# VectorE reordered over two lanes, and taking over the rounding of the query and key parts, in a causal attention stage

**Profiler page.** How to read it: one execution, slowest core, us unless ns; L and a number is a source line. 1 busy time by engine, 2 the same in 40 slices (tenths; PEclk the granted TensorE clock), 3 DMA queues, 4 the chain that set the end, 5 groups by cost and what they waited for, 6 DMA issues and landing times.

```text
span 423.8 us, 9034 instructions; the slowest of 8 cores (420.7 to 423.8 us)
## 1 busy us (share of the span) xinstructions
PE 383.0 (90%) x2868; PEld 283.0 (67%) x2868; DVE 248.0 (59%) x985; ACT 267.1 (63%) x692; POOL 196.2 (46%) x315
## 2 busy tenths in 40 slices
PE   1599998999999999999899757999999999996996
PEld 1466665566656655666788735887787877864885
DVE  1866744543554445430358776877686776834684
ACT  1368987988888888884036432676575675662364
POOL 1623433433343434441000339999799798640000
PEclk9999999999999999999999996999999999998699
DMA  7710000000000000000000028203000000000001
GB/s 168 208 39 2 0 2 2 1 2 0 2 2 1 3 2 0 2 1 2 2 0 2 1 57 183 61 23 79 2 3 2 1 3 1 2 2 2 1 2 50
DMA packets 10990, 9.68 MB, mean 23 GB/s; under 512 B 2336, under 2 KB 8384, under 8 KB 10944
## 3 DMA queue, kind: packets, MB, share of 16 engines
q1 hardware_dynamic: 9600, 8.25, 8.0%
q10 hardware_dynamic: 1344, 0.85, 0.8%
HBM read 4.38 MB, written 0.52 MB: 12 GB/s over the span
## 4 chain that ended last, share of the span: by engine, by line
PE 72%; DVE 7%; ACT 7%; issue 6%; POOL 5%; DMA 2%; SPq 0%; DVEq 0%; POOLq 0%; ACTq 0%
PE R L1192 13%; PE O L1078 9%; PE R L1181 7%; PE R L1113 7%; PE O L1156 7%; PE R L1098 7%; ACT units L555 4%; PE O L970 3%; PE O L1143 3%; PE O L972 2%; PE O L971 2%; POOL units L419 2%; DMA tokens<-in 2%; PE O L1008 2%; PE R L970 2%
## 5 line engine op out<-in xcount | busy, mean ns | idle before, releaser
L419 POOL TENSOR_SCALAR units<-units,inverse_sum 128x128 f32<-128x128 f32 (+3 forms) x128 | 67.8, 535 | 107.7 <-DVE inverse_sum L816 107.7
L825 DVE CUSTOM_DVE_ANT_0 units<-R,causal 128x128 f32<-128x128 f32 (+3 forms) x128 | 61.3, 480 | 82.0 <-issue 71.2
L582 ACT ACTIVATE probs_t<-R 128x512 f32<-128x512 f32 x128 | 75.5, 600 | 51.9 <-PE R L1192 46.4
L879 DVE CUSTOM_DVE_ANT_0 units<-R,decay 128x512 f32<-128x512 f32 x128 | 85.6, 691 | 34.8 <-issue 29.7
L428 POOL TENSOR_SCALAR units<-units,max_b 128x512 f32<-128x512 f32 x128 | 87.7, 703 | 16.0 <-DVE max_b L879 15.7
L1192 PE MATMUL R<-ident,units 128*128 128x128 f32 x512 | 77.7, 275 | 1.8 <-DVE max_b L879 1.4
L555 ACT ACTIVATE units<-units,neg_max 128x128 f32<-128x128 f32 (+3 forms) x128 | 72.9, 570 | 5.0 <-DVE neg_max L825 5.0
L1192 PEld LDWEIGHTS R<-ident,units 128*128 128x128 f32 x512 | 63.2, 142 | 12.6 <-issue 4.4
L1181 PE MATMUL R<-k_pad,parts 128*128 128x512 f32 x128 | 62.2, 493 | 4.3 <-POOL k_pad L409 4.3
L547 ACT ACTIVATE probs_t<-R 128x128 f32<-128x128 f32 (+3 forms) x128 | 55.7, 440 | 4.3 <-PE R L1113 4.3
L1113 PE MATMUL R<-ident,units 128*128 128x128 f32 x320 | 53.8, 288 | 4.8 <-POOL units L419 2.7
(11 more groups left out here) (135 smaller groups left out, 557.9 us busy)
## 6 DMA issues: line engine op xcount, KB each, us to landing
parts<-heads_a SPq DMA_DIRECT2D x32, 128.0 KB, 2.4
heads_a<-in SPq DMA_DIRECT2D x2, 512.0 KB, 9.2
tokens<-in SPq DMA_DIRECT2D x2, 256.0 KB, 6.8
probs_t<-in ACTq DMA_DIRECT2D x2, 256.0 KB, 6.7
probs_t<-in SPq DMA_DIRECT2D x2, 256.0 KB, 9.4
wo_sb<-in SPq DMA_DIRECT2D x1, 512.0 KB, 10.6
out<-tokens SPq DMA_DIRECT2D x4, 128.0 KB, 1.9
decay<-in SPq DMA_DIRECT2D x1, 448.0 KB, 6.7
```

What stands on the lines that cost most here:

```text
L419: nc.gpsimd.tensor_scalar(probs_a[l][:, m % P_SLOTS[A], 0:cols], probs_a[l][:, m % P_SLOTS[A], 0:cols], inverse_sum[l][:, m:m + 1], 1.0, A ...
L582: nc.scalar.activation(probs_tb[l][:, t // 2 % PT_SLOTS_B, :, P * (i % 2):P * (i % 2) + P], turned_bank(l, B, t)[:, :].rearrange("p (j q) ...
L825: nc.vector.tensor_tensor_reduce(out=probs_a[l][:, n % P_SLOTS[A], 0:cols], in0=scores_bank(l, n)[:, 0:cols], in1=causal[:, SEQ - cols:SEQ ...
L879: nc.vector.tensor_tensor_reduce(out=logits_b[l][:, e % P_SLOTS[B], :], in0=scores_bank(l, e)[:, :], in1=decay[:, first:first + SEQ], scal ...
```

**Starting point.**

- time, median of 3 runs: 426.25 us (425.09 to 426.47)
- profiled execution: its time, its span on the slowest core: 425.79 us, 423.8 us
- granted TensorE clock of the cores: 0.974 to 0.983
- busy share of the span: PE, PEld, ACT, DVE, POOL: 90%, 67%, 63%, 59%, 46%
- chain that ended last: PE, DVE, ACT, issue, POOL: 72%, 7%, 7%, 6%, 5%
- stage A: about 30 to 200 us of the span

**Computes.**

```python
def _L0_attn_a_ref(x, Wq, Wk, Wv, Wo):          # H = 16, dk = dv = 64
    q = (x @ Wq).reshape(B, S, H, dk)
    k = (x @ Wk).reshape(B, S, H, dk)
    v = (x @ Wv).reshape(B, S, H, dv)
    scores = jnp.einsum('bqhd,bkhd->bhqk', q / math.sqrt(dk), k)
    scores = scores + jnp.where(causal, 0.0, -jnp.inf).astype(scores.dtype)
    attn = jax.nn.softmax(scores, axis=-1)
    out = jnp.einsum('bhqk,bkhd->bqhd', attn, v).reshape(B, S, H * dv)
    return x + out @ Wo
```

**Modification.** In slots in which both lanes are in stage A, VectorE now does both lanes' reciprocals, then both lanes' masks with maxima, then both lanes' parts. For the parts of these slots (2 to 15 of each lane) it makes the rounded high half itself by a copy from the bank and then the low half; ScalarE no longer does so. Parts 0 and 1 and every other engine stay as they were.

```diff
--- before.py
+++ after.py
@@ -229,7 +229,7 @@
 
 
         x_used, va_psum, va_ready = sems("x_used"), sems("va_psum"), sems("va_ready")
-        qa_psum, qa_ready, qa_split = sems("qa_psum"), sems("qa_ready"), sems("qa_split")
+        qa_psum, qa_ready, qa_split, part_rounded = sems("qa_psum"), sems("qa_ready"), sems("qa_split"), sems("part_rounded")
         sa_done, max_ready, exp_ready = sems("sa_done"), sems("max_ready"), sems("exp_ready")
         inverse_ready, norm_ready = sems("inverse_ready"), sems("norm_ready")
         ta_done, pta_ready, pva_done, oa_ready = sems("ta_done"), sems("pta_ready"), sems("pva_done"), sems("oa_ready")
@@ -554,8 +554,6 @@
                     act.wait_ge(max_ready[l], e + 1)
                     nc.scalar.activation(probs_a[l][:, e % P_SLOTS[A], 0:cols], probs_a[l][:, e % P_SLOTS[A], 0:cols], ACT.Exp, scale=-1.0,
                                          bias=neg_max[l][:, e:e + 1], accum_out=row_sum[l][:, e:e + 1]).then_inc(exp_ready[l], 1)
-                if n % TILES == 1 and n // TILES + 2 < HEADS_A:
-                    keep_part(l, n // TILES + 2)
                 place = n % (V_HEADS * TILES) - VALUES_AT - 1
                 if n < UNITS and 0 <= place < V_STEPS:
                     keep_values_a(l, V_STEPS * (n // (V_HEADS * TILES)) + place)
@@ -695,6 +693,13 @@
                 dve.wait_ge(qa_ready[l], c + 1)
                 nc.vector.tensor_tensor(part_lo(l, c), part_bank(l, c)[:, :], part_hi(l, c).bitcast(f32), ALU.subtract).then_inc(qa_split[l], 1)
 
+            def round_and_split_part(l, c):
+
+                dve.wait_ge(qa_psum[l], c + 1)
+                nc.vector.tensor_copy(part_hi(l, c), part_bank(l, c)[:, :]).then_inc(part_rounded[l], 1)
+                dve.wait_ge(part_rounded[l], c - 1)
+                nc.vector.tensor_tensor(part_lo(l, c), part_bank(l, c)[:, :], part_hi(l, c).bitcast(f32), ALU.subtract).then_inc(qa_split[l], 1)
+
             def deviations(l, stage, j, src):
 
                 steps = 2 * 3
@@ -802,18 +807,22 @@
                     nc.vector.tensor_tensor(stream[l][:, tiles, :], src[l][:, tiles, :], O[l][:, :].rearrange("p (i d) -> p i d", d=DIM)[:, tiles, :],
                                             ALU.add).then_inc(mixed[l], 1)
 
-            def step_a(l, n):
+            def prepare_a(l, n):
                 if (l, n) == (0, SPLIT_EXPERTS_AT):
                     dve.wait_ge(l_we, 16 * 2)
                     split_weights(wg_sb[:, :], wg_hi, wg_lo, 2)
                     split_weights(we_raw, we_hi, we_lo, 3)
                 if (l, n) == (0, PREPARE_B_AT):
                     prepare_b()
+
+            def invert_sum(l, n):
                 m = n - 2
                 if 0 <= m < UNITS:
 
                     dve.wait_ge(exp_ready[l], m + 1)
                     nc.vector.reciprocal(inverse_sum[l][:, m:m + 1], row_sum[l][:, m:m + 1]).then_inc(inverse_ready[l], 1)
+
+            def mask_and_maximum(l, n):
                 if n < UNITS:
 
                     cols = P * (unit_a(n)[1] + 1)
@@ -825,8 +834,26 @@
                     nc.vector.tensor_tensor_reduce(out=probs_a[l][:, n % P_SLOTS[A], 0:cols], in0=scores_bank(l, n)[:, 0:cols], in1=causal[:, SEQ - cols:SEQ],
                                                    scale=1.0, scalar=3e38, op0=ALU.add, op1=ALU.min,
                                                    accum_out=neg_max[l][:, n:n + 1]).then_inc(max_ready[l], 1)
+
+            def part_a(l, n):
                 if n % TILES == 1 and n // TILES + 2 < HEADS_A:
-                    split_part(l, n // TILES + 2)
+                    round_and_split_part(l, n // TILES + 2)
+
+            def step_a(l, n):
+                prepare_a(l, n)
+                invert_sum(l, n)
+                mask_and_maximum(l, n)
+                part_a(l, n)
+
+            def both_a(n):
+                for l in LANES:
+                    prepare_a(l, n[l])
+                for l in LANES:
+                    invert_sum(l, n[l])
+                for l in LANES:
+                    mask_and_maximum(l, n[l])
+                for l in LANES:
+                    part_a(l, n[l])
 
             def first_residual(l):
 
@@ -950,7 +977,7 @@
                     normalise(l, B, 1, resid[l])
                 mixture(l, B, k)
 
-            run(head_a, step_a, tail_a, head_b, step_b, tail_b)
+            run(head_a, step_a, tail_a, head_b, step_b, tail_b, both_a)
 
         @block.tensor
         def _(pe):
```

**Outcome.** Run time went up by 1.2%.

The changed kernel took 431.29 us (median) against 426.33 us: 1.0121 times the time before, 95% interval 1.0098 to 1.0145. That is slower by 5.0 us, and just outside the range that was forecast. The ratio is one of means and leaves out one of the four executions after, 452.4 us, in which part of the chip ran at a lower clock.

The account below looks back on a forecast made before the run. It took TensorE to bound the kernel where the change acts, busy 48.3 of 50 us. Gains of 3.6 us against 4.5 us lost made about +0.8 us: 426.8 us predicted, range 422.0 to 431.0.

Parts of the forecast that it names:

- 4.5 us lost: Slots where the values product behind the parts is lane 1's: it waits until about 162.2, 6 times 0.75 us.
- 3.6 us gained: Slots with lane 0's product next: transposes earlier, 7 times 0.3 us, plus 1.5 us from lane 1's earlier maxima.
- the later maxima are hidden behind the 2.3 us of that product: Slots with parts: maxima coming later on VectorE cost nothing, as the values product runs 2.3 us meanwhile.
- 4 us at most from lane 1's transposes: 14 slots with parts: reciprocals first, so GpSimd's product is done early and lane 1's transposes come about 0.3 us earlier.
- 1.5 us from maxima no longer behind reciprocals: One slot in four: lane 1's maximum no longer stands behind a reciprocal, 0.1 us each, 1.5 us in all.
- lane 1's values product waits for lane 1's part: Some 6 slots: lane 1's part is split at 162.1 after four VectorE passes, its product 0.7 to 0.8 us later.
- ScalarE's copies were worth nothing as busy time: 28 copies leaving ScalarE, 0.60 us each, gain nothing as busy time; what counts is what TensorE waits for.
- The forecast's other side, faster: Short bank copy, lane 1's parts in time: full gain of 14 slots and ScalarE's shorter queue remain, 421.5 us; faster 0.33.

**Why the forecast missed: the steady part came out close, the opening and the clock were left out.**

The forecast gave 426.8 us, with a range up to 431.0. The kernel took 431.3 us against 426.3 us before, 5.0 us more. The forecast's terms (4.5 us lost, 3.6 us gained) make 0.9 us, its sum says 0.8, and its figure lies only 0.5 us over the kernel before. With chances of 0.38 for slower and 0.33 for faster, that the sign came out right says little.

Three stretches of each core's span are told apart here by TensorE's work: the opening, from stage A's first scores to the first values product; the steady part, from there to the last values product; and the rest.

**The main cause** is VectorE's rounding of five parts in the opening. Each part costs VectorE a second pass of 0.68 to 0.69 us. In those slots TensorE has no product of 2.3 us to run meanwhile, and waits: the reciprocals of the next slots stand behind the passes, GpSimd's multiplication behind the reciprocals, and TensorE's transposes behind GpSimd. With these five parts rounded by ScalarE again and all 23 later ones by VectorE, the kernel took 425.8 us against 425.6 us of the kernel before on the same chip: the loss was gone. With VectorE rounding in the opening alone it took 425.9 us, 3.8 us more than with no rounding on VectorE (422.1 us; 3.3 us by the ratios to the kernel before, as the two ran on different chips). The 23 later parts cost about as much, 3.7 us, but a loss there was in the forecast.

**The step that failed** is "the later maxima are hidden behind the 2.3 us of that product": that what comes later on VectorE costs nothing because a values product runs meanwhile. It was read in a slot at 160 us and taken for all 14 slots with parts. The first values product comes in lane 0's slot 14, so the slots with parts 1, 5 and 9 (slot 1 with lane 0's part alone) have none behind them. There the extra passes made the opening 3.1 us longer at full clock: 28.96 us with TensorE kept at 2.4 GHz, 25.85 us with the same order and no rounding on VectorE.

**The term that was missing** is TensorE's clock. The lulls (1.43 and 1.20 us on the slowest core) went with a granted clock of 0.5 for up to 7 us of the opening, which six of eight cores of the kernel before did not show. With 20 transposes of the identity in these lulls all eight cores stayed at full clock in the opening and the kernel took 428.1 us, 3.2 us less than the change, or 2.2 us less by the ratios to the kernel before in the two comparisons. In the opening this is 1.4 to 2.9 us by core. The rest behind the steady part differs between cores too, from 220.4 to 223.8 us over all the kernels that ran, so the total cannot be split more finely. The Trainium skill, "TensorE: Matmul & The Clock Gate", section "What's actually happening", says that the default state is throttled and activity releases it; the run with the filled lulls agrees.

**What held, in the steady part.** The forecast had 4 us at most from lane 1's transposes, which no longer wait for a reciprocal behind lane 0's work, in 14 slots, and 1.5 us from maxima no longer behind reciprocals, if nothing ate them. With VectorE's new order alone, and ScalarE still rounding, the steady part fell from 148.6 to 145.0 us and the opening by 0.3 us, 3.9 us in all, and the kernel took 422.1 us (0.9925 times, 0.9898 to 0.9953). Both gains can be seen in the trace: 0.27 to 0.32 us at lane 1's transposes in each of nine slots with parts of the steady part, and steps of 0.06 to 0.12 us elsewhere, 1.1 us together.

The loss had the forecast mechanism as well: lane 1's values product waits for lane 1's part, the last of VectorE's four passes. With lane 1's part made first in those slots, the steady part fell by 2.0 us to 147.2 us, and the distances between products that had grown to 12.6 us were back at 11.4. The forecast had such a product 0.7 to 0.8 us later than before. Measured is 0.85 us in every second one of them (1.15 us idle, less 0.3 us from the new order), and 0.2 us in the others (0.40 us idle), where lane 0's values run first and fill part of it. Three times 1.15 and twice 0.40 us are 4.3 us, and the steady part is 4.2 us longer than with the order alone. Net the steady part grew from 148.6 to 149.2 us, 0.6 us where 0.8 was forecast. That five products were held up and not six, and that they had two sizes, was not foreseen. Counted as the forecast does, from the kernel before, the held-up products lost about 3.0 us in the steady part (3 times 0.85 and 2 times 0.2) where 4.5 was forecast, and the other slots gained about 2.4 where 3.6 was forecast: the mechanisms held, both terms were too large by a third or more, and that the difference came out close is luck. The idle times of TensorE in the steady part of core 5, first the change, then the order alone:

```profile
PE O L1105 <- issue: 4.3, 5, 1.1
PE R L1140 <- DVE neg_max L834: 1.7, 9, 0.2
PE R L1125 <- ACT probs_t L547: 1.2, 4, 0.4
PE O L997 <- ACT tokens L515: 0.4, 2, 0.2
```

```profile
PE R L1142 <- DVE neg_max L836: 1.7, 9, 0.2
PE R L1127 <- ACT probs_t L547: 1.6, 4, 0.7
PE O L999 <- ACT tokens L515: 0.4, 2, 0.2
```

The one line that the rounding adds is the values product (L1105 of the kernel after) with 4.3 us.

**That ScalarE's copies were worth nothing as busy time** held as well. ScalarE became 11.9 us less busy and the kernel slower. The work moved from an engine that had slack where it counts to one whose queue TensorE waits for in just these slots. A pass costs VectorE more, too: 0.69 us against 0.60 us on ScalarE for the same 128x512 from PSUM. The Trainium skill, "VectorE: DVE Perf Modes", section on the TRN2 errata, gives 120 + FD cycles at 0.96 GHz and 172 + FD at 1.2 GHz for such copies; by that, an estimate, 0.66 and 0.57 us, and the traces' 0.69 and 0.60 agree to about 5%.

**The forecast's other side, faster**, was 421.5 us if the extra passes came in time. They did not, but the half of the change that has no extra passes came close to it, with 422.1 us.

What stays open: the 3.1 us at full clock split over the first three slots with parts as 0.57, 1.45 and 1.10 us, which was read from one core's instructions and not tried apart. Why the rest behind the steady part takes 221.3 to 221.4 us on two cores after and 223.7 us on six was not tried; those six lost 5.1 us of clock time near 392 to 405 us (time at half clock counted half), the two others 1.7 us. About 1.5 us of the whole change's time is also more than its two regions of rounding and its order add up to when each is tried alone, within what the intervals allow.

**What to carry to other kernels.**

A wait that is hidden behind a long product in the steady state is exposed where the pipeline has not yet reached that product: read the first rounds of a loop by themselves, and price a change there too. Split a change that reorders and also moves work: here the reordering alone gains 3.5 us, and the move costs 8 to 9 us on top of it. When several results leave one queue, make first the one that the next consumer in its own order needs, not always the one of the same lane.

**What the runs showed of the hardware.**

A lull of TensorE of little over a microsecond can cost about as much again in clock. In the opening of the changed kernel there were two lulls, of 1.43 and of 1.03 to 1.67 us by core, and every core had stretches at 1.2 GHz worth 1.7 or 3.4 us of lost clock time; with the lulls filled by transposes, but for 0.63 us of the second, no core lost any. In the kernel before, where the first lull was 0.86 us, six of eight cores kept the full clock in the opening and the two others lost 1.7 us. Transposes of the identity were enough to hold the clock. The link is not one to one: with the order alone the first lull was 0.77 to 0.87 us, and four of eight cores lost 1.7 us; and on two cores of the changed kernel the clock fell only behind the second lull, 1.65 us, and not at the first.
